# Every second round of a graph layer summed densely, and the node work of each round given its own place in a step

## The chip, the cores and the metric

One Trainium2 chip, one core. The metric is device time in microseconds (us) from one launch to its end, median of several runs.

## The reference

Four graph layers over 6250 nodes (128 features) and 206250 edges sorted by target node, each followed by a residual and a layer norm. The change is in the second layer, a graph convolution:

```python
x = fea @ Wlin.T + blin                       # then batch norm, leaky relu
h = x @ Wg.T
norm = dinv[src] * dinv[dst]                  # dinv = 1/sqrt(degree)
out = segment_sum(norm[:, None] * h[src], dst) + bg
return log_softmax(out, axis=1)
x = layernorm(x + out)                        # outside; then products for layer three
```

So for each target node the rows `h[src]` of its edges are added up. The third layer needs, for each edge, the scale of its relation (16 kinds, 8 heads); those rows are made during the second layer as well.

## The kernel before

**Rounds.** Edges lie in tiles of 128, 16 tiles to a round, 101 rounds (`NR`). A round's target nodes fit a window of 128 columns of the accumulator `acc1`, which `add_round` moves along.

**Two ways to sum a round.** A *gathered* round fetches its 2048 source rows with 16 indirect DMAs from GpSimd's queue (line 1389, buffers for eight slots of four tiles, which is two rounds), and TensorE multiplies each tile with a one-hot of its targets that VectorE made (`edge_onehot`, line 1643; `sum_tile`, line 1477). A *dense* round fetches nothing: the layer's whole table lies in SBUF as three bf16 pieces (`pieces`), in 49 blocks of 128 nodes. VectorE codes each edge as two one-hots (`edge_codes`, lines 1666 and 1667), TensorE multiplies them into a table of counts, source node by target slot (`build`, line 1491, 16 times in a round, into two PSUM banks in turn), ScalarE copies each into `counts` (`keep_counts`, line 1610), then 49 matmuls multiply counts and table (`dense_product`, line 1501), ScalarE copies the result (`zs`, line 1629) and `dense_sum` (line 1507, in the next step) spreads the slots over the window. `dense(i)` says which rounds are dense: of seven, numbers 1, 3 and 5; 43 in all, with 58 gathered.

**Steps.** A step is a gathered round `i` and, where round `i + 1` is dense, that round `d` beside it. Each engine runs a program written out in this order; semaphores join them. On TensorE a step is 16 tile sums with the count products between them, then the dense product. ScalarE copies ten counts, does the node work, copies six more, then waits for the dense product and copies it. VectorE has four slots, one for four tiles: the next gathered round's one-hots, the next dense round's codes, and in the first slot the previous dense round's sum; after the fourth the gathered round's sum, on which TensorE's next step waits.

**Node work.** Once all edges of a unit of 512 nodes are in, the unit goes through eight stages, one for each further round (`due`, `unit`): 0 transposes on TensorE and the layer's end on VectorE, up to a maximum; 1 exponentials and a logarithm on ScalarE, then residual and statistics on VectorE; 2 the root on ScalarE, scale and shift on VectorE; 3 the normalised rows on ScalarE (line 1582) and a small load; 4 transposes, their copy (line 1586) and type one-hots; 5 and 6 two products each (lines 1429 and 1430) and their copies (line 1594); 7 three stores (lines 1598 to 1600). Eleven units begin within the rounds, the first at rounds 11, 19, 27, 35, then 44, 52, 60, 68, then 77, 85, 93; two are left for after the last round.

**Relation rows.** For each pair of rounds SP loads the edges' kinds (line 1365), VectorE makes one-hots (`edge_types`, line 1649), TensorE multiplies them with the scales (`relation_rows`, line 1411, eight passes) and ScalarE keeps the product of each round (`keep_relations`, line 1553), and stores four rounds at a time (line 1556).

In the kernel before, the node stages and relation work of both rounds of a step (`rounds_of`: the dense round before it, and its own) have one place on each engine: on TensorE after the eighth tile, on ScalarE after the tenth count copy, on VectorE in the second slot. Which of two programs runs is read from the flag `close_i` (lines 433 to 439), which is set where no tile's targets span seven nodes or more.

Of the kernel before, what the change touches and what calls it, by code (L numbers as in the profile page):

```python
# [26 lines left out]
KT = 4  # L27
SLOTS = 4
ROUND = KT * SLOTS
NR = -(-E // (P * ROUND))  # L30
# [39 lines left out]
MD = ROUND * WD  # L70
NB = 49
CW = NB * WD
CYCLE, DENSE = 7, (1, 3, 5)
SPLIT = 32
DL0 = T * H2 - T // 2
MV0 = TW - NR
# [51 lines left out]
def build(nc, a, out):  # L128
    ctx = ExitStack()
    with ctx:  # L130
# [517 lines left out]
        STAGES = 9  # L648
# [664 lines left out]
        STAGES = 8  # L1313
# [8 lines left out]
        def before_step(n):  # L1322

            return steps[n - 1][1] if n else None

        def rounds_of(n):

            return [r for r in (before_step(n), steps[n][0]) if r is not None]

        def pieces(lo, hi):  # L1330
            return pieces_a[:, lo:hi] if hi <= SPLIT else pieces_b[:, lo - SPLIT:hi - SPLIT]

# [28 lines left out]
        with nc.Block() as block:  # L1361
# [38 lines left out]
            def _(pe):  # L1400
# [14 lines left out]
                def program(narrow):  # L1415
# [88 lines left out]
                    def dense_sum(dn):  # L1504
# [2 lines left out]
                            m = nc.tensor.matmul(slot_ps, zs[:, c * P:(c + 1) * P], slot_oh[:, dn % 2, :], start=c == 0, stop=c == 2)  # L1507
                        m.then_inc(summed, 1)

                    if not narrow:  # L1510
                        by_pairs(pe, wide_round)
                    else:
                        dn = 0
                        for n, (i, d) in enumerate(steps):
                            for s in range(ROUND):
                                sum_tile(n, i, s)
                                if d is not None:
                                    for q in range(s * KT // 3, min((s + 1) * KT // 3, ROUND)):
                                        build(dn, q)
                                if s == KT - 1 and before_step(n) is not None:  # L1520
                                    dense_sum(dn - 1)
                                if s == 2 * KT - 1:
                                    for r in rounds_of(n):
                                        if r % 2 == 0:
                                            relation_rows(r // 2)
                                        for u, k in due(r, STAGES):
                                            unit(u, k)
                            if d is not None:
                                dense_product(dn)
                                dn += 1  # L1530
# [5 lines left out]
            def _(act):  # L1536
# [22 lines left out]
                def program(narrow):  # L1559
                    def unit(u, k):  # L1560
                        at = nodes_of(u)
                        if k == 1:
                            act.wait_ge(top_ready, u + 1)
                            for j, t_ in enumerate(tiles_of(u)):
                                m = nc.scalar.activation(xst[:, u % 2, j * P:(j + 1) * P], by_node[:, t_, :], ACT.Exp, bias=nmx[:, t_:t_ + 1], accum_out=sums[:, t_:t_ + 1])
                            m.then_inc(logs, 1)
                            act.wait_ge(logs, 2 * u + 1)
                            nc.scalar.activation(sums[:, at], sums[:, at], ACT.Ln).then_inc(logs, 1)
                        if k == 2:
                            act.wait_ge(end_var, u + 1)  # L1570
                            nc.scalar.activation(w["rstd"][:, at], w["var"][:, at], ACT.Ln).then_inc(end_ln, 1)
                            act.wait_ge(end_ln, u + 1)
                            nc.scalar.activation(w["rstd"][:, at], w["rstd"][:, at], ACT.Exp, scale=-0.5).then_inc(end_rstd, 1)
                        if k == 3:
                            act.wait_ge(typed, u)
                            act.wait_ge(hp, 4)
                            for j in range(3):
                                act.dma_start(tyrow[32 * j:32 * j + NTYPE, 0:len(tiles_of(u)) * P],
                                              a["type_row"][0, columns_of(u)].partition_broadcast(NTYPE)).then_inc(tr_ld, 16)
                            act.wait_ge(end_scaled, u + 1)  # L1580
                            for t_ in tiles_of(u):
                                nc.scalar.activation(xn[:, t_, :], by_node[:, t_, :], ACT.Identity, scale=w["rstd"][:, t_:t_ + 1],
                                                     bias=w["shift"][:, t_:t_ + 1]).then_inc(end_x, 1)
                        if k == 4:
                            act.wait_ge(x_t, u + 1)
                            nc.scalar.copy(xst[:, u % 2, 0:len(tiles_of(u)) * P].rearrange("p (k f) -> p k f", f=P), by_tiles(bank_y, u)).then_inc(x_copied, 1)
                        if k in (5, 6):
                            for j, t_ in enumerate(tiles_of(u)):
                                if j // 2 != k - 5:
                                    continue  # L1590
                                if j == 0 and 0 < u < GROUPS4 - 1:
                                    act.wait_ge(stored, 48 * u)
                                act.wait_ge(kvq_mm, t_ + 1)
                                nc.scalar.copy(staging(u)[:, j, :], (bank_x, bank_y)[j % 2]).then_inc(kvq_copied, 1)
                        if k == 7:
                            act.wait_ge(kvq_copied, at.stop)
                            rows_ = staging(u)[:, 0:len(tiles_of(u)), :]
                            act.dma_start(kv_d[columns_of(u), :].rearrange("(t p) f -> p t f", p=P), rows_[:, :, 0:2 * P]).then_inc(stored, 16)
                            act.dma_start(q_d[columns_of(u), :].rearrange("(t p) f -> p t f", p=P), rows_[:, :, 2 * P:3 * P]).then_inc(stored, 16)
                            act.dma_start(skip_d[columns_of(u), :].rearrange("(t p) f -> p t f", p=P), rows_[:, :, 3 * P:4 * P]).then_inc(stored, 16)  # L1600

                    def keep_counts(dn, s):
                        q = dn * ROUND + s
                        if s == 0:
                            if dn:
                                act.wait_ge(dense_mm, dn)
                            else:
                                act.wait_ge(left_ready, 2 * GROUPS4)
                        act.wait_ge(built, q + 1)
                        nc.scalar.copy(counts[:, :, s * WD:(s + 1) * WD], build_ps[q % 2].rearrange("p (h d) -> p h d", d=WD)).then_inc(a_kept, 1)  # L1610

                    if not narrow:
                        for i in range(NR):
                            keep_relations(i)
                    else:
                        dn = 0
                        for n, (i, d) in enumerate(steps):
                            if d is not None:
                                for s in range(10):
                                    keep_counts(dn, s)  # L1620
                            for r in rounds_of(n):
                                keep_relations(r)
                                for u, k in due(r, STAGES):
                                    unit(u, k)
                            if d is not None:
                                for s in range(10, ROUND):
                                    keep_counts(dn, s)
                                act.wait_ge(dense_mm, dn + 1)
                                nc.scalar.copy(zs, dense_ps).then_inc(z_kept, 1)
                                dn += 1  # L1630
                    for u, k in rest(narrow):
                        unit(u, k)
# [8 lines left out]
            def _(dve):  # L1641
# [28 lines left out]
                def program(narrow):  # L1670
# [48 lines left out]
                    def add_round(i, part_):  # L1719
# [2 lines left out]
                        dve.wait_ge(acc_step, i + 8)  # L1722
                        dve.tensor_tensor(at, at, part_, ALU.add).then_inc(acc_step, 1)

                    e = Steps(dve, end_dve)
                    if not narrow:
                        by_pairs(dve, wide_round)
                    else:
# [3 lines left out]
                        for n, (i, d) in enumerate(steps):  # L1732
                            for b in range(SLOTS):
# [4 lines left out]
                                    add_round(before_step(n), slot_ps)  # L1738
                                if d is not None and dn + 1 < len(dense_rounds):
                                    edge_codes(dn + 1, b)  # L1740
                                if b == 1:
                                    for r in rounds_of(n):
                                        if r % 2 == 1 and r < NR - 1:
                                            edge_types(r // 2 + 1)
                                        for u, k in due(r, STAGES):
                                            unit(u, k)
                            add_round(i, PS[0][:, 0, 0:P])
                            if d is not None:
                                dn += 1
                    for u, k in rest(narrow):  # L1750
# [767 lines left out]
        STAGES = 8  # L2518
# [308 lines left out]
```

## Time and profile before

| | |
|---|---|
| median of 3 runs | 7688.36 us (7681.16 to 7693.24) |
| profiled execution | 7680.24 us, span 7678.4 us |
| mean granted TensorE clock | 0.754 |
| TensorE matmul, busy | 5170.1 us (67%) |
| VectorE, busy | 4906.2 us (64%) |
| ScalarE, busy | 2231.4 us (29%) |
| GpSimd, busy | 5485.8 us (71%) |
| gathers of the second layer | 924, 876 us busy |

The second layer's edge rounds lie between 2168 and 3395 us of the span. The shares are means over four layers with different limits, so only the rows of that stretch say what bounds it. The numbers of lines are those of the kernel before; 1.2 and 2.4 GHz are TensorE's two clock levels, and a granted clock of 0.50 in a stretch is the lower, 1.00 the higher.

### The profile page before, as it was taken

What the parts mean: (1) busy time and instruction counts of PE and PEld (TensorE: products, weight loads), DVE (VectorE), ACT (ScalarE), POOL (GpSimd) and SP (SyncE); (2) the same over time, 40 slices, a digit from 0 to 9 for tenths busy, and PEclk for the clock granted to TensorE, in tenths of its full rate; (3) what the DMA queues carried; (4) which work ended last, traced back from release to release, by engine and by line L of the source; (5) the groups of instructions that cost most, each with busy time, mean ns of one, the idle gap of its engine ahead of it and who ended that gap; (6) DMA issues with size and microseconds to landing.
All of it is one profiled execution on the core that took longest, in us unless ns stands there. A gap on an engine that the chain in (4) does not pass through costs nothing. (4 is left out here: it accounts for less than half of the span.)

```text
span 7678.4 us, 90142 instructions
## 1 busy us (share of the span) xinstructions
PE 5170.1 (67%) x27934; PEld 4148.3 (54%) x27934; DVE 4906.2 (64%) x11929; ACT 2231.4 (29%) x3727; POOL 5485.8 (71%) x5781
## 2 busy tenths in 40 slices
PE   3555555555657777766666666666478888788887
PEld 3545554555546665545555555555455555555554
DVE  6676767677665555547777777777745555555555
ACT  0011100011143333330000000000366666666665
POOL 5777777777657777747777777777357777777776
PEclk6666666666678888887777777777778888888888
DMA  6433334343322222235555555555222232222222
GB/s 190 115 112 113 114 111 115 110 115 110 95 67 75 79 79 79 77 87 178 166 165 164 165 164 165 165 164 163 70 75 74 74 77 74 75 75 74 75 75 61
DMA packets 378924, 841.24 MB, mean 110 GB/s; under 512 B 123085, under 2 KB 197920, under 8 KB 360448
## 3 DMA queue, kind: packets, MB, share of 16 engines
q0 software_dynamic: 210112, 491.75, 24.1%
q1 hardware_dynamic: 142698, 317.80, 12.8%
q10 hardware_dynamic: 25616, 25.61, 1.0%
q8 instruction: 243, 3.98, 0.2%
q14 instruction: 255, 2.09, 0.1%
HBM read 799.01 MB, written 35.72 MB: 109 GB/s over the span
## 5 line engine op out<-in xcount | busy, mean ns | idle before, releaser
L784 POOL DMA_INDIRECT PM<-gat_table,src_idx x1612 | 1530.3, 949 | 547.2 <-issue 482.2
L1929 POOL DMA_INDIRECT PM<-hgt_kv_table,src_idx x1612 | 1524.1, 945 | 555.4 <-issue 466.7
L2567 POOL DMA_INDIRECT TMP<-schnet_table,src_idx x1612 | 1534.6, 952 | 527.0 <-issue 490.0
L871 PE MATMUL ps<-PM 128*128 128x139 f32 x3232 | 763.9, 426 | 66.7 <-DVE PM L1029 66.5
L2689 DVE TENSOR_TENSOR PM<-ps,TMP 128x512 f32<-128x512 f32 x404 | 279.2, 691 | 826.3 <-issue 508.2
L2597 PE MATMUL ps<-PM 128*128 128x128 f32 x3232 | 548.2, 323 | 345.5 <-DVE PM L2692 237.8
L871 PEld LDWEIGHTS ps<-PM 128*128 128x128 f32 x3232 | 721.1, 319 | 73.1 <-DVE PM L1029 72.8
L2597 PEld LDWEIGHTS ps<-PM 128*128 128x128 f32 x3232 | 490.3, 232 | 392.6 <-issue 391.5
L1389 POOL DMA_INDIRECT PM<-gcn_table,src_idx x576 | 546.9, 949 | 190.9 <-issue 168.6
L1955 PE MATMUL ps<-TMP 128*128 128x128 f32 x3232 | 631.2, 358 | 33.4 <-DVE TMP L2037 22.3
L1972 PE MATMUL ps<-PM 128*128 128x136 f32 x3232 | 554.8, 328 | 83.3 <-issue 73.4
L1955 PEld LDWEIGHTS ps<-TMP 128*128 128x128 f32 x3232 | 561.1, 261 | 65.1 <-DVE TMP L2037 51.5
L1972 PEld LDWEIGHTS ps<-PM 128*128 128x128 f32 x3232 | 498.4, 229 | 132.4 <-issue 120.9
L2577 PE MATMUL ps<-PM,WA 50*128 50x512 f32 x808 | 537.0, 750 | 10.9 <-DMA PM<-in_attrT 10.9
L2584 PEld LDWEIGHTS ps<-WA,PM 128*128 128x128 f32 x3232 | 529.0, 232 | 17.7
L2057 DVE TENSOR_TENSOR TMP<-ps,PM 128x512 f32<-128x512 f32 x404 | 278.3, 689 | 389.5 <-DMA PM<-hgt_kv_table,src_idx 150.9
L2584 PE MATMUL ps<-WA,PM 128*128 128x128 f32 x3232 | 526.0, 316 | 0.0
L1389 POOL DMA_INDIRECT TMP<-gcn_table,src_idx x348 | 329.4, 947 | 226.8 <-issue 187.9
L1988 PE MATMUL ps<-ident,TMP 128*1 128x128 f32 x101 | 37.5, 371 | 646.0 <-DVE TMP L2107 646.0
L2692 DVE SCALAR_TENSOR_TENSOR PM<-iota_f,lr,TMP 128x128 f32<-128x128 f32 x1616 | 459.0, 345 | 0.0
L2666 ACT ACTIVATE PM<-ps,cols 128x1024 f32<-128x1024 f32 x202 | 224.8, 1113 | 754.3 <-PE ps L2577 754.3
L1643 DVE TENSOR_TENSOR TMP<-ps,lr 128x512 f32<-128x512 f32 x232 | 158.4, 686 | 423.4 <-PE ps L1477 420.7
(429 smaller groups left out, 9940.8 us busy)
## 6 DMA issues: line engine op xcount, KB each, us to landing
PM<-local_dst_row SPq DMA_DIRECT2D x101, 1024.0 KB
PM<-local_dst_row SPq DMA_DIRECT2D x202, 512.0 KB, 3.9
PM<-in_attrT SPq DMA_DIRECT2D x101, 400.0 KB
PM<-gat_table,src_idx POOLq DMA_INDIRECT x1612
PM<-hgt_kv_table,src_idx POOLq DMA_INDIRECT x1612
TMP<-schnet_table,src_idx POOLq DMA_INDIRECT x1612
PM<-in_rel_pack SPq DMA_DIRECT2D x51, 256.0 KB
PM<-gcn_table,src_idx POOLq DMA_INDIRECT x576
```

The costliest lines, as they stand in the source:

```text
L784: pool.indirect_dma_start(out=g[:, par, t, 0:TAB0], out_offset=None, in_=tab0_d, in_offset=bass.IndirectOffsetOnAxis(ap=src_idx[:, i * ROU ...
L871: m = nc.tensor.matmul(PS[1][:, par, 0:GW], o, row_, start=b + k == 0, stop=b + k == SLOTS + KT - 2)
L1389: pool.indirect_dma_start(out=g[m % DEEP][:, k, :], out_offset=None, in_=tab1_d, in_offset=bass.IndirectOffsetOnAxis(ap=src_idx[:, t:t + 1 ...
L1929: pool.indirect_dma_start(out=g[:, par, t, 0:2 * P], out_offset=None, in_=kv_d, in_offset=bass.IndirectOffsetOnAxis(ap=src_idx[:, i * ROUN ...
L1955: m = nc.tensor.matmul(q_ps[b % 2][:, k, :], ohT[:, b % 2, k * P:(k + 1) * P], window_of(narrow, qw, i, b, k), start=True, stop=True)
L1972: m = nc.tensor.matmul(sums_ps, o, row_, start=b % 2 == 0 and k == 0, stop=b % 2 == 1 and k == KT - 1)
L2567: pool.indirect_dma_start(out=g[:, b, k, :], out_offset=None, in_=tab3_d, in_offset=bass.IndirectOffsetOnAxis(ap=src_idx[:, (i * SLOTS + b ...
L2577: nc.tensor.matmul(zb[b], w1, attr[:, par, b * KT * P:(b + 1) * KT * P], start=True, stop=True).then_inc(z_mm, 1)
L2584: m = nc.tensor.matmul(wb[b % 2][:, k, :], soft[:, b % 2, k * P:(k + 1) * P], w2, start=False, stop=(k == KT - 1), skip_group_check=True)
L2597: m = nc.tensor.matmul(sb_[bank][:, c:c + P], msg[:, b % 2, k, :], oh[:, b % 2, k, :], start=start, stop=stop)
L2689: dve.tensor_tensor(msg[:, b % 2, :, :], wb[b % 2], g[:, b, :, :], ALU.mult).then_inc(msg_done, 1)
L2692: m = dve.scalar_tensor_tensor(oh[:, b % 2, k, :], iota_f[:, :], lr[:, t_], cw[:, t_].to_broadcast([P, P]), ALU.is_equal, ALU.mult)
```

## The change

`CYCLE, DENSE` become 2 and (1,): every odd round below 100 is dense (50), every even one gathered (51). The node work of a step gets two places. The dense round of the step before keeps the middle one (TensorE: after the eighth tile; ScalarE: after the tenth count copy; VectorE: second slot). The gathered round's goes to the end: TensorE after all tiles and ahead of the dense product, ScalarE after all count copies and ahead of the copy of the dense product, VectorE after the gathered round's sum. The relation one-hots of a pair of rounds, made in the middle of the step that multiplies them, are made at the end of the step before; their product goes from the middle to the end on TensorE.

```diff
-CYCLE, DENSE = 7, (1, 3, 5)
+CYCLE, DENSE = 2, (1,)
...
-        def rounds_of(n):
-
-            return [r for r in (before_step(n), steps[n][0]) if r is not None]
...
+                    def for_nodes(r):                          # TensorE
+                        if r % 2 == 0:
+                            relation_rows(r // 2)
+                        for u, k in due(r, STAGES):
+                            unit(u, k)
...
-                                if s == 2 * KT - 1:
-                                    for r in rounds_of(n):
-                                        if r % 2 == 0:
-                                            relation_rows(r // 2)
-                                        for u, k in due(r, STAGES):
-                                            unit(u, k)
+                                if s == 2 * KT - 1 and before_step(n) is not None:
+                                    for_nodes(before_step(n))
+                            for_nodes(i)
                             if d is not None:
                                 dense_product(dn)
...
+                    def for_nodes(r):                          # ScalarE
+                        keep_relations(r)
+                        for u, k in due(r, STAGES):
+                            unit(u, k)
...
-                            for r in rounds_of(n):
-                                keep_relations(r)
-                                for u, k in due(r, STAGES):
-                                    unit(u, k)
+                            if before_step(n) is not None:
+                                for_nodes(before_step(n))
                             if d is not None:
                                 for s in range(10, ROUND):
                                     keep_counts(dn, s)
+                            for_nodes(i)
+                            if d is not None:
                                 act.wait_ge(dense_mm, dn + 1)
                                 nc.scalar.copy(zs, dense_ps).then_inc(z_kept, 1)
...
+                    def for_nodes(r):                          # VectorE
+                        if r % 2 == 0 and r < NR - 1:
+                            edge_types(r // 2 + 1)
+                        for u, k in due(r, STAGES):
+                            unit(u, k)
...
-                                if b == 1:
-                                    for r in rounds_of(n):
-                                        if r % 2 == 1 and r < NR - 1:
-                                            edge_types(r // 2 + 1)
-                                        for u, k in due(r, STAGES):
-                                            unit(u, k)
+                                if b == 1 and before_step(n) is not None:
+                                    for_nodes(before_step(n))
                             add_round(i, PS[0][:, 0, 0:P])
+                            for_nodes(i)
```

## Rows read from the trace of the kernel before

**Rows 1.** Line of the gathers, whole trace: duration ns min/median/max; idle before (us, times)
```profile
...
L1389 POOL DMA_INDIRECT PM<-gcn_table,src_idx x576: 938/944/1435, 2183.4 to 3373.8; - x192
L1389 POOL DMA_INDIRECT TMP<-gcn_table,src_idx x348: 938/944/1442, 2168.3 to 3353.8; - x174
...
  PE ps L1477: 61.2, 41
...
```

**Rows 2.** Waits, 2205 to 3395 us: waiter <- waited for: us, times, longest
```profile
...
PE ps L1491 <- ACT AC L1610: 93.1, 75, 10.0
...
PE ps L1411 <- DVE PM L1649: 63.4, 19, 4.7
...
```

**Rows 3.** TensorE in order of time: start, us, line, operation, count [idle before <- releaser]
```profile
2205.18 0.47 PE L1491 MATMUL ps<-AC 128*128 128x343 bf16 x1 [23.88 <-DVE AC L1667]
...
2216.44 5.38 PE L1501 MATMUL ps<-xT,AC 128*112 128x384 bf16 x32 [0.30 <-PE ps L1477]
...
2241.22 5.38 PE L1501 MATMUL ps<-xT,AC 128*112 128x384 bf16 x32 [0.30 <-PE ps L1477]
...
2605.36 1.02 PE L1429 MATMUL ps<-WB,PM 128*128 128x512 f32 x2
...
2607.52 1.00 PE L1411 MATMUL ps<-PM 128*128 128x64 f32 x8
...
2623.00 5.38 PE L1501 MATMUL ps<-xT,AC 128*112 128x384 bf16 x32 [0.30 <-PE ps L1477]
...
2659.99 0.38 PE L1477 MATMUL ps<-TMP 128*128 128x128 f32 x2
...
2702.40 0.31 PE L1491 MATMUL ps<-AC 128*128 128x343 bf16 x1 [2.17 <-DVE AC L1667]
...
2706.27 5.39 PE L1501 MATMUL ps<-xT,AC 128*112 128x384 bf16 x32 [0.30 <-PE ps L1477]
...
2724.22 1.97 PE L1411 MATMUL ps<-PM 128*128 128x64 f32 x8 [4.52 <-DVE PM L1649]
...
3321.70 5.38 PE L1501 MATMUL ps<-xT,AC 128*112 128x384 bf16 x32 [0.30 <-PE ps L1477]
...
3348.77 5.38 PE L1501 MATMUL ps<-xT,AC 128*112 128x384 bf16 x32 [0.30 <-PE ps L1477]
...
3384.16 2.96 PE L1501 MATMUL ps<-PM,AC 128*112 128x384 bf16 x17
...
```

**Rows 4.** Busy us of each engine in a stretch, PEclk (granted clock), DMA share, GB/s
```profile
...
2702.90:2706.20 3.30, 3.07 (x14) 2.34 (x12) 2.61 (x3) 1.71 (x4) 2.67 (x3) 0.50 0.62 178
...
```

**Rows 5.** ScalarE in order of time
```profile
...
2619.39 2.89 ACT L1610 CAST AC<-ps 128x343 bf16<-128x343 f32 x6 [0.43 <-PE ps L1491]
...
2639.04 0.41 ACT L1565 ACTIVATE PM<-AC,asd 128x128 f32<-128x128 f32 x1
...
2640.70 1.28 ACT L1568 ACT_TABLE_LOAD   x1
...
2663.58 2.35 ACT L1610 CAST AC<-ps 128x343 bf16<-128x343 f32 x5 [0.54 <-PE ps L1491]
...
2667.39 1.65 ACT L1582 ACTIVATE xn<-AC,rows 128x128 f32<-128x128 f32 x4 [0.82 <-issue]
2668.94 0.27 ACT L1553 COPY PM<-ps 128x128 f32<-128x128 f32 x1
...
2701.68 3.07 ACT L1610 CAST AC<-ps 128x343 bf16<-128x343 f32 x6 [1.91 <-issue]
...
```

**Rows 6.** VectorE in order of time
```profile
...
2622.10 0.68 DVE L1685 TENSOR_TENSOR AC<-ps,xT 128x512 f32<-128x512 f32 x1
...
2626.65 0.69 DVE L1643 TENSOR_TENSOR TMP<-ps,lr 128x512 f32<-128x512 f32 x1
...
2632.04 0.27 DVE L1723 TENSOR_TENSOR AC<-AC,ps 128x128 f32 x1
...
2669.42 0.67 DVE L1649 TENSOR_TENSOR PM<-PM,ps 128x512 f32<-128x512 int32 x1
...
```

## What was predicted

> **What bounds the second layer now.** I read the gathers on GpSimd first, then the list of waits, then each engine in order of time. All 924 gathers of the layer stand in [rows 1]: the usual one is busy 0.944 us and about 0.30 us of issue follows, some 1.25 us each, so a round of 16 takes 20.0 us. Waiting for a free buffer makes up only 61.2 us of a layer that runs from TensorE's first count product at 2205.2 to the end of the last dense product at 3384.16 + 2.96 = 3387.1 [rows 3]: 1181.9 us. The 57 steps in it (43 with a dense round beside the gathered one, 14 without) average 20.7 us: GpSimd is within a few per cent of being the bound. TensorE is close behind. Its two largest waits for another engine [rows 2] are for ScalarE's copies of counts (93.1 us) and VectorE's relation one-hots (63.4 us in 19 waits). Where two dense steps follow each other, dense product to dense product takes 25.9 us (mean of 28 pairs; in [rows 3] the first, 2216.44 to 2241.22, is 24.8, the last, 3321.70 to 3348.77, 27.1); the steps without a dense round let TensorE catch up. So dropping gathers pays only as far as a dense step falls below 1181.9 / 50 = 23.6 us; that is the figure to work out.
>
> **What the change does to the amounts.** Dense rounds go from 43 to 50, gathered ones from 58 to 51. GpSimd loses 7 x 16 = 112 gathers, 7 x 20.0 = 140 us, and the seven short steps they feed vanish. VectorE makes 28 fewer edge one-hots and 28 more groups of codes; ScalarE 7 x 16 more count copies. The stretch becomes 50 dense steps in a row. Their floor is GpSimd's 20.0 us, 1000 us in all, a gain of 182 us. Now what TensorE needs, from the start of a step (t = 0).
>
> **A dense step without node work.** In the step that begins at 2659.99 [rows 3], ScalarE's tenth count copy ends at 2663.58 + 2.35 = 2665.93 [rows 5], t = 5.9. Then comes the kept relation row, 0.27 (2668.94 in [rows 5]), and six more copies, 2.89 [rows 5]: all counts at T = 9.1. TensorE's last four tiles end after that: in the step whose copies end at 2619.39 + 2.89 = 2622.28 the dense product starts at 2623.00, 0.7 later [rows 3, 5]. The relation product, so far hidden between the count products, now stands behind the tiles, in the open: 1.0 (row 2607.52). The 49 dense matmuls take 5.39 for 32 and 2.96 for 17, overlapping: 8.1. Step: 9.1 + 0.7 + 1.0 + 8.1 = 18.9 us. VectorE reaches the end of its second slot at 2669.42, t = 9.4, needs 5.4 for slots three and four (2626.65 to 2632.04) and 0.3 for the round sum [rows 6]: 15.1, so it is not last.
>
> **The relation one-hots.** They move from the second slot of the same step to the end of the step before. The 4.5 us wait at 2724.22 [rows 3], one of the 19, goes: TensorE will find the one-hots ready. The moved instruction waits for the relation product of its own step, done at t = 10.8; VectorE comes to it at 15.1, so nothing stands still. Behind it are the even round's node stage and the next step's first one-hot. SP's load of the next types hangs on it alone and moves with it, with a step of 20 us for it. So nothing is added, and if VectorE came early it would lose the difference. ScalarE's store of four relation rows stays in the middle of the step, every second one: the six copies at 2619.39 stand 0.43 behind it [rows 5]; 25 x 0.4 = 10 us.
>
> **The node stages.** Eleven units with eight stages, one per round, from round 11. Each step now does the odd round's stage in the middle and the even round's at its end, instead of both in the middle. At the end, ScalarE's work lies beside the dense product (8.1 us of cover; the copy of the dense sums and the next step's dense sum queue behind it). The longest, exponentials and logarithm, takes 2639.04 to 2640.70 + 1.28 = 2641.98 [rows 5] and the logarithm of four columns, say 0.2 more: 3.2; hidden, unless VectorE's maximum comes late. In the middle it delays the last six copies by its full length. A wait that long costs more than itself: after the 2.17 us wait at 2702.40 the granted clock is 0.50, the 1.2 GHz level [rows 4]; counts to dense product then takes 2704.75 to 2706.27 = 1.5 instead of 0.7, and a relation product 1.97 instead of 1.00 [rows 3, 5]. That is 0.8 to 1.8; I add 1.3. Stages by number:
> - 0: VectorE 2622.10 to 2626.65, 4.5 [rows 6]; TensorE some 0.5 (half a relation product). 1: ScalarE 3.2. 2: a table load like the 1.28 at 2640.70 and two short ones of 0.2: 1.7. 3: four of 1.65 in sum and 0.82 of issue: 2.5. 4: TensorE 0.5, a copy of 0.7 (the count copy's 0.47 by 512/343). 5 and 6: two products, 2605.36 to 2607.52, 2.2. 7: store issues 1.9 (before the copies at 2701.68).
>
> Seven units begin on an odd round. Their steps: stage 0 in the middle sets VectorE's path, 9.4 + 4.5 + 5.4 + 0.4 = 19.7; stage 2 in the middle, 18.9 + 1.7 + 1.3 = 21.9; stage 4 in the middle and 5 at the end, 18.9 + 0.7 + 2.2 = 21.8; stage 6 in the middle, 18.9 + 2.0 = 20.9 (its copies run beside its products). Sum 84.3 for four steps.
> Four units begin on an even round: stage 7 in the middle and the next stage 0 at the end, 18.9 + 1.9 + 1.3 + 0.5 = 22.6; stage 1 in the middle, 18.9 + 3.2 + 1.3 = 23.4; stage 3, then 4, 18.9 + 2.5 + 1.3 + 0.5 = 23.2; stage 5, then 6, 18.9 + 2.0 + 2.2 = 23.1. Sum 92.3.
> In all: first step as now, 2205.2 to 2224.5, 19.3; five without node work, 94.5; seven odd units, 7 x 84.3 - 20.9 = 569.2 (the last step has no dense round); one between, 19.4; four even ones, 4 x 92.3 - 0.5 = 368.7; stores 10. That is 1081 us, 21.6 a step. The gain is 1181.9 - 1081 = 101 us. The end of the layer, the last gathered round and two left-over units, has the same work as now. The profiled execution took 7680.2 us (span 7678.4), the median is 7688.4: 7688 - 101 = 7587 us.
>
> **Bounds.** Cold clock 0.8 or 1.8 in the 19 steps that have it: 10 us either way. If every middle stage were hidden, 20.0 a step: 7506. If ScalarE's middle stages cost twice their length (the list of waits shows one of 10.0), some 70 us are lost: 7657.
>
> **A page that speaks against it.** The gathers stay at 0.938 to 0.944 us in their lower half, with a longest of 1.44, while VectorE works beside them [rows 1]. The Trainium skill (SBUF — State Buffer, "SBUF: two separate sides") says that GpSimd cannot write a transfer's descriptors while VectorE holds the port the two share, in certain of its modes. By that rule the denser VectorE stretch would slow the gathers; the trace could agree only in the few longest, and the gain would shrink by rival 4's price.
>
> **Rivals.**
> 1. GpSimd stays the bound: 20.0 us a step, 7506. For it: the steps without node work take less, and two rounds of buffers average the rest. Against: seven of the eight steps with node work above are over 20, and two rounds of buffers are spent once. 0.12.
> 2. The gain is halved by VectorE: its late end of one step carries into the next, so that stages 0 and 1 come on top of TensorE's path (say 1 us a step): 7637. Against: 15.1 us of work leaves 4 us and more. 0.15.
> 3. Slower: odd stages in the middle hold the counts as both do now, and no step without a dense round is left to catch up. At the 25.9 of today's pairs, 50 steps take 1295, 113 longer: 7801. It decides from 23.6 us a step, 2.0 above my mean. For it: 93.1 us of waits on count copies. Against: 63.4 us of one-hot waits and the back-to-back chain of two stages go. 0.09.
> 4. Gathers slow down beside VectorE, all at 1.44 + 0.30: 27.9 a step, 1395, 213 longer, 7901; from 1.48 a gather it turns the sign. 0.02.
> That the changed kernel falls back to its other program is excluded: the flag for that (lines 433 to 439) is taken over all tiles, whatever rounds are dense. The forecast (20.6 to 22.4 a step, 7537 to 7626) has 0.62.
>
> **Numbers.** 7587; range 7510 to 7655, which takes in rival 1 and the doubled stages. A measurement here can tell about 0.2%, 15 us. Faster 0.86 (forecast, rivals 1 and 2, less a few shortfalls), within it 0.04, slower 0.10.
>
> **What would show it.** Right: 812 gathers; the one-hot wait gone from TensorE's list; dense products 19 to 23.5 us apart, wider in rounds 44 to 75; GpSimd's wait for TensorE grown past 61 us. Wrong: distances of 20.0 flat (rival 1), TensorE waiting for the round sum in most steps (rival 2), or 24 and more (rival 3).

## Result and the profile after

The changed kernel takes 7572.25 us (median; 7557.31 to 7574.73) against 7689.95 us before: ratio 0.9845, 95% interval 0.9828 to 0.9862, so 1.6% faster. The forecast was 7587 us. The profiled execution is 122.9 us shorter than that of before. From the first count product to the end of the last dense product the layer takes 2209.05 to 3271.48 = 1062.4 us instead of 1181.9: 119.5 us. From there to the third layer's first matmul it is 60.9 instead of 63.9 us; what is left is drift in other layers.

Of the kernel after, the gathers, then the busy times of the layer's stretch and of three shorter ones (TensorE, its weight loads, VectorE, ScalarE, GpSimd, granted clock, DMA share, GB/s), then the waits:

```profile
...
L1385 POOL DMA_INDIRECT PM<-gcn_table,src_idx x500: 938/944/1454, 2187.1 to 3231.2; - x167
L1385 POOL DMA_INDIRECT TMP<-gcn_table,src_idx x312: 938/944/1289, 2172.1 to 3246.2; - x156
...
  PE ps L1473: 67.2, 30
...
```

```profile
...
2209.00:3271.50 1062.50, 942.31 (x5758) 728.61 (x5759) 724.25 (x1262) 506.58 (x1188) 741.59 (x783) 0.96 0.28 78
2755.00:2760.50 5.50, 5.20 (x24) 4.42 (x24) 5.14 (x6) 1.68 (x4) 4.25 (x5) 0.50 0.32 89
...
2780.50:2782.00 1.50, 1.50 (x7) 1.10 (x6) 1.25 (x9) 1.21 (x3) 1.09 (x2) 0.50 0.17 44
...
3157.00:3161.00 4.00, 4.00 (x16) 3.20 (x16) 4.00 (x6) 1.40 (x4) 2.83 (x3) 0.50 0.23 66
...
```

```profile
...
PE ps L1487 <- ACT AC L1609: 84.2, 122, 3.6
...
PE ps L1407 <- PE ps L1473: 15.6, 51, 0.5
...
PE ps L1473 <- DVE AC L1727: 3.4, 8, 0.6
...
```

Of the kernel before, the layer's stretch, then a wait:

```profile
...
2205.00:3387.00 1182.00, 931.19 (x5484) 728.61 (x5485) 684.71 (x1206) 457.09 (x1069) 848.41 (x895) 0.89 0.27 76
...
```

```profile
...
PE ps L1477 <- DVE AC L1723: 52.1, 17, 9.3
...
```

812 gathers instead of the 924 of [rows 1], as long as before, and GpSimd waits 67.2 us for TensorE: it is not the bound. The 63.4 us for relation one-hots [rows 2] are gone; the relation product waits for its own engine only (15.6 us). The wait for ScalarE's counts is 84.2 us in 122 waits, but none is over 3.6 us, where one of 10.0 stood before. The round sum costs TensorE 3.4 us; in the kernel before it was 52.1 us in 17 waits, the longest 9.3, its third wait, which the prediction did not price. The three waits together fall from 208.6 to 87.6 us, 121.0 less, where the layer is 119.5 us shorter; TensorE's busy time in it hardly changes (931.2 and 942.3 us).

One step in which stage 1 stands in ScalarE's middle (TensorE, then ScalarE):

```profile
...
2769.49 0.38 PE L1473 MATMUL ps<-TMP,PM 128*128 128x128 f32 x2
...
2779.22 0.31 PE L1487 MATMUL ps<-AC 128*128 128x343 bf16 x1 [3.21 <-ACT AC L1609]
...
2781.16 1.85 PE L1473 MATMUL ps<-TMP,PM 128*128 128x128 f32 x8
2783.32 1.08 PE L1407 MATMUL ps<-PM 128*128 128x64 f32 x8 [0.30 <-PE ps L1473]
2784.23 5.36 PE L1497 MATMUL ps<-xT,AC 128*112 128x384 bf16 x32
...
2792.23 0.38 PE L1473 MATMUL ps<-TMP 128*128 128x128 f32 x2
...
```

```profile
...
2773.07 2.34 ACT L1609 CAST AC<-ps 128x343 bf16<-128x343 f32 x5 [0.54 <-PE ps L1487]
2775.29 0.28 ACT L1552 COPY PM<-ps 128x128 f32<-128x128 f32 x1
2775.44 0.41 ACT L1564 ACTIVATE PM<-AC,asd 128x128 f32<-128x128 f32 x1
...
2777.11 1.28 ACT L1567 ACT_TABLE_LOAD   x1
...
2778.52 1.55 ACT L1609 CAST AC<-ps 128x343 bf16<-128x343 f32 x3
...
```

The step runs from 2769.49 to 2792.23. TensorE stands still for 3.21 us before 2779.22, the time of ScalarE's exponentials and logarithm between the tenth count copy and the eleventh; the stop has the predicted length of 3.2. Behind it the granted clock is 0.50 (2780.50 to 2782.00 above) and the last eight tile sums take 1.85 us, where they take 1.07 at the higher clock (at 2273.46). By the relation product at 2783.32 the clock is back.

### The profile page after: what moved, and what is told of

Same layout as the page of the kernel before. It is cut to its first block and busy times, and to the rows that moved or that the text cites. A ratio compares the mean times of both kernels' runs of the same rounds, so it can differ in the third digit from the quotient of the medians.

```text
span 7555.5 us, 90758 instructions
## 1 busy us (share of the span) xinstructions
PE 5190.3 (69%) x28207; PEld 4151.1 (55%) x28207; DVE 4942.5 (65%) x11985; ACT 2280.6 (30%) x3846; POOL 5380.0 (71%) x5669
## 5 line engine op out<-in xcount | busy, mean ns | idle before, releaser
L1385 POOL DMA_INDIRECT PM<-gcn_table,src_idx x500 | 474.4, 949 | 186.8 <-issue 147.5
L1385 POOL DMA_INDIRECT TMP<-gcn_table,src_idx x312 | 295.3, 947 | 206.8 <-issue 178.8
L1609 ACT CAST AC<-ps 128x343 bf16<-128x343 f32 x800 | 366.1, 506 | 75.0 <-PE ps L1487 46.5
```

The source lines that it names most:

```text
L1385: pool.indirect_dma_start(out=g[m % DEEP][:, k, :], out_offset=None, in_=tab1_d, in_offset=bass.IndirectOffsetOnAxis(ap=src_idx[:, t:t + 1 ...
```

## Experiments

Times of a layer below are from the first count product to the end of the last dense product, as above.

**1. The cycle alone.** All of the old places, with

```diff
-CYCLE, DENSE = 7, (1, 3, 5)
+CYCLE, DENSE = 2, (1,)
```

> Only the cycle is changed: every odd round dense, node work and relation work of both rounds still in the one middle place. My theory (the places and the early one-hots are what brings a dense step below 23.6 us): in every step TensorE waits in its middle for VectorE's relation one-hots, 4.5 us as now, and both rounds' stages hold the counts; steps near the 25.9 us of today's pairs, some 1290 us for the 50, 7750 to 7810 us in all, slower than the kernel before. Rival (the dense share is the gain): near the changed kernel's 7572 us.

Measured: 7872.7 us, ratio 1.0229 (1.0212 to 1.0246): slower than before. The layer takes 1357.7 us, 27.2 a step.

```profile
...
POOL TMP L1389 <- PE ps L1477: 190.8, 48, 7.7
PE ps L1411 <- DVE PM L1649: 190.1, 49, 4.9
POOL PM L1389 <- PE ps L1477: 187.6, 47, 7.7
...
```

```profile
...
2210.00:3568.00 1358.00, 1043.97 (x5759) 803.82 (x5760) 725.12 (x1262) 510.77 (x1189) 741.60 (x783) 0.85 0.22 61
...
```

TensorE waits for the one-hots 49 times, 190.1 us; GpSimd in turn waits 378 us for TensorE; the granted clock is 0.85. More dense rounds by themselves lose some 176 us. That is rival 3, made real, and worse than the 1295 us of its price; the granted clock of the layer was 0.89 before.

**2. The places alone.** The changed kernel with the old cycle:

```diff
-CYCLE, DENSE = 2, (1,)
+CYCLE, DENSE = 7, (1, 3, 5)
```

> Only the places and the early one-hots are changed, the cycle stays at seven rounds with three dense. My theory: the waits for one-hots go, but GpSimd's 58 rounds of 20.0 us stand, so at most 1181.9 - 57 x 20.0 = 42 us are to be had, and 30 to 42 come: 7648 to 7660 us. Rival (the places alone are the gain): near 7572 us.

Measured: 7636.4 us, ratio 0.9925 (0.9908 to 0.9941); the layer 1124.5 us, 57.4 less than before.

```profile
...
L1385 POOL DMA_INDIRECT PM<-gcn_table,src_idx x576: 941/947/1387, 2189.6 to 3332.6; - x192
L1385 POOL DMA_INDIRECT TMP<-gcn_table,src_idx x348: 941/947/1413, 2174.5 to 3312.6; - x174
...
  PE ps L1473: 7.3, 24
...
```

```profile
...
PE ps L1473 <- DMA TMP<-gcn_table,src_idx: 50.9, 25, 6.6
...
PE ps L1473 <- DMA PM<-gcn_table,src_idx: 32.8, 19, 4.8
...
```

GpSimd now hardly waits (7.3 us) and TensorE waits 83.7 us for rows to arrive (50.9 and 32.8): with 58 gathered rounds GpSimd is the bound, as the theory said. The cap of 42 us was too low: the first gather starts at 2174.5 and TensorE's first count product at 2211.45, so GpSimd has 37 us of gathers, nearly two rounds, done by then, a head start that a stretch counted from TensorE's first product gets for nothing.

**3. The one-hots back in the middle of their step.** The product stays at the end.

```diff
-if r % 2 == 0 and r < NR - 1:
+if r % 2 == 1 and r < NR - 1:
     edge_types(r // 2 + 1)
```

> The changed kernel with the relation one-hots put back into VectorE's second slot of the step that multiplies them; their product stays at the step's end on TensorE. My theory: the product now comes at t = 10 of a step and VectorE has the one-hots at t = 9.4 + 0.6, so almost nothing is lost: within 15 us of 7572. Rival (the step ahead is what removed the wait): 50 waits of some 4 us, 7700 us or more.

Measured: 7587.85 us, ratio 0.9861 (0.9844 to 0.9877); the layer 1078.6 us, 16.2 more than the changed kernel. Slightly above what was expected, far below the rival. The product moved to the end waits for late one-hots only where VectorE is behind, for short times:

```profile
...
PEld ps L1407 <- DVE PM L1653: 10.2, 18, 1.2
```

**4. One-hots a step ahead, all else in the old places**, every second round dense:

```diff
-if r % 2 == 1 and r < NR - 1:
-    edge_types(r // 2 + 1)
 for u, k in due(r, STAGES):
     unit(u, k)
 ...
 add_round(i, PS[0][:, 0, 0:P])
+if i < NR - 1:
+    edge_types(i // 2 + 1)
```

> Every odd round dense and the relation one-hots made a step ahead, at the end of VectorE's step; the relation product and both rounds' node stages stay in the one middle place. It lies between the run with the cycle alone (1357.7 us for the 50 steps) and the changed kernel (1062.4 us) and splits their 295 us. Theory A (the one-hot wait is the larger part): the 49 waits of 190 us go and the clock comes back with them, 1110 to 1150 us, 7620 to 7665 us in all. Theory B (the back-to-back stages are the larger part): 1220 us or more, 7730 us or more.

Measured: 7750.6 us, ratio 1.007 (1.0053 to 1.0087); the layer 1231.7 us.

```profile
...
PE ps L1491 <- ACT AC L1610: 169.3, 95, 9.3
...
ACT PM L1565 <- DVEq L1696: 47.6, 8, 6.0
...
```

Theory B. Of the 295 us between the cycle alone and the changed kernel, the early one-hots, put in first, give 126, and the places, which take in the move of the relation product, 169. With both rounds' stages back to back ScalarE holds the counts for up to 9.3 us (169.3 in all). It waits itself for VectorE between one stage and the next: its exponentials wait 47.6 us in 8 waits (the row with DVEq, VectorE's instruction queue).

**5 and 6. A dose of ScalarE work, in the middle or at the end of each step:**

```diff
+for x in range(2):
+    nc.scalar.copy(spare, ones[:, :].unsqueeze(1).to_broadcast([P, 5, P])).then_inc(dosed, 1)
+    act.wait_ge(dosed, 2 * n + x + 1)
```

> The changed kernel with two copies of 128 x 640 to a spare tile added to ScalarE's middle place in every step, about 1.7 us in sum by the count copy's length. My theory: work in the middle delays the last six counts by its full length, so 50 x 1.7 = 85 us and something for the clock: 7650 to 7690 us. Rival (GpSimd or VectorE sets the pace and ScalarE has room): under 20 us more, 7590 us.

> The same two added copies at ScalarE's end place instead, after all count copies and ahead of the copy of the dense sums. My theory: they lie beside the dense product's 8.1 us and cost nothing: within 10 us of the changed kernel's 7572. Rival (ScalarE's total sets the pace): 50 x 1.7 = 85 us more, as in the middle.

Measured in the middle: 7674.85 us, the layer 1159.4 us, 97 us more than the changed kernel, 1.94 a step. At the end: 7574.3 us, the layer 1065.0 us, 2.6 more. The dose and the stop it makes, in the kernel that has it in the middle:

```profile
...
2621.34 2.35 ACT L1611 CAST AC<-ps 128x343 bf16<-128x343 f32 x5 [0.54 <-PE ps L1489]
2623.56 1.48 ACT L1628 CAST PM<-ones 128x640 bf16<-128x640 f32 x2
2625.07 0.28 ACT L1554 COPY PM<-ps 128x128 f32<-128x128 f32 x1
...
```

```profile
...
PE ps L1489 <- ACT AC L1611: 142.5, 124, 4.9
...
```

1.5 us of work costs 1.9 us a step between the counts, where the layer's granted clock is 0.92 instead of 0.96, and nothing behind them. ScalarE is busy for less than half of the layer (506.6 of 1062.5 us above): it is where its work stands that costs.

**7. ScalarE's stages 1, 2, 3 and 7 of the odd round to the end of the step:**

```diff
 if before_step(n) is not None:
-    for_nodes(before_step(n))
+    for_nodes(before_step(n), (0, 4, 5, 6), True)
 if d is not None:
     for s in range(10, ROUND):
         keep_counts(dn, s)
-for_nodes(i)
+if before_step(n) is not None:
+    for_nodes(before_step(n), (1, 2, 3, 7), False)
+for_nodes(i, range(STAGES), True)
```

Here the last argument says whether the relation row is kept; on VectorE stages 1 and 2 of that round go from the second slot to the third.

> The changed kernel with ScalarE's stages 1, 2, 3 and 7 of the odd round moved from the middle to the end of the step (VectorE's stages 1 and 2 of that round one slot later, in the third); 4, 5 and 6 stay in the middle. My theory: the three units that begin on an even round fall from 23.8 to about 21 us a step, the others lose some 2 us where stage 2 stood, and GpSimd's 20.0 us a round becomes the bound: 50 steps in about 1015 to 1030 us against 1062, 7525 to 7545 us. Rival (VectorE's chain takes over, since its stage 1 now waits for ScalarE's): no gain, 7565 us or more.

Measured: 7508.1 us, ratio 0.9758 (0.9742 to 0.9774); the layer 998.8 us, 63.6 less than the changed kernel, more than expected.

**8. The relation product back in TensorE's middle**, with the early one-hots; ScalarE keeps both rows at the end:

```diff
...
-if r % 2 == 0:
-    relation_rows(r // 2)
...
 if s == 2 * KT - 1:
+    relation_rows(i // 2)
     if before_step(n) is not None:
         for_nodes(before_step(n))
...
```

> As the run before, and the relation product moved back to TensorE's middle place with the early one-hots kept, both rows of it kept by ScalarE at the step's end. TensorE's open path falls by another 1.0 us a step and ScalarE's middle by 0.3 to 0.7. My theory: GpSimd's 20.0 us bounds by then, so 50 steps take 1000 to 1015 us, 7505 to 7525 us, and no more is to be had. Rival (TensorE still the bound): the full 50 x 1.3 = 65 us below the run before.

Measured: 7502.05 us, ratio 0.9749 (0.9733 to 0.9766): the best version, 2.5% faster than the kernel before and 1.0% faster than the changed one (0.9749 / 0.9845). The layer takes 990.3 us.

```profile
...
  PE ps L1473: 6.1, 20
...
```

```profile
...
2207.00:3197.40 990.40, 908.76 (x5758) 707.05 (x5759) 724.41 (x1263) 503.77 (x1189) 742.47 (x783) 1.00 0.28 84
...
```

GpSimd waits 6.1 us and TensorE's clock is whole. The layer gains 8.5 us over run 7, whose clock is 1.00 as well: near what I expected with GpSimd as the bound, and far from the rival's 65. The next run shows whether GpSimd is the cause. Why the rival's gain didn't come stands in a step without node work, on TensorE and then on ScalarE:

```profile
...
2249.11 1.02 PE L1407 MATMUL ps<-PM 128*128 128x64 f32 x8
...
2254.20 2.13 PE L1497 MATMUL ps<-xT,AC 128*112 128x384 bf16 x12 [0.30 <-PE ps L1473]
```

```profile
...
2247.46 2.34 ACT L1609 CAST AC<-ps 128x343 bf16<-128x343 f32 x5 [0.54 <-PE ps L1487]
2250.59 2.88 ACT L1609 CAST AC<-ps 128x343 bf16<-128x343 f32 x6 [0.78 <-PE ps L1487]
...
```

The product (2249.11, 1.02 long) stands between count products, and ScalarE's last six copies wait 0.78 us for TensorE at 2250.59. So the middle doesn't hide it; it delays the counts by most of its length instead of the dense product by all of it. The step is 18.34 us (2235.86 to 2254.20), where the changed kernel has 18.5 and 19.0.

**9. A quarter of the gathers left out of that version:**

```diff
-for k in range(KT):
+for k in range(KT if m < DEEP or not thin else KT - 1):
...
```

> As the run before, but from the third round on one gather in four is left out and TensorE multiplies the older rows in that place: a quarter of the gathered messages is left out. GpSimd's round falls to 15.0 us. My theory (GpSimd bounds the run before): the steps fall to TensorE's own 17.7 to 19.5 us, 50 steps in 920 to 970 us, 40 us or more below the run before. Rival (TensorE or VectorE bounds it): no change.

Measured: 7502.2 us; the layer 992.4 us. No change.

```profile
...
L1385 POOL DMA_INDIRECT PM<-gcn_table,src_idx x380: 938/944/1192, 2181.6 to 3152.9; - x190
...
  PE ps L1473: 248.5, 59
...
```

GpSimd now waits 248.5 us and nothing gets faster. So the version above is not bound by GpSimd. What is left is TensorE, busy for 908.8 of its 990.4 us, and the counts that it waits for; which share each has was not tried. Run 8 had my number for a wrong reason: the rival was right about the bound and wrong about what the product costs in the middle. That TensorE's steps came to GpSimd's 20 us a round is chance.

## Why the prediction came out as it did

**Right: a dense step is worked out from its rows.** Distances between the starts of dense products (50 in the kernel after, the first at 2219.71, the last at 3263.32), means by kind of step; the one step between odd and even units, forecast 19.4, measured 19.5, stands outside:

| stages in the step | steps | forecast | measured |
|---|---|---|---|
| none | 5 | 18.9, and 0.4 in every second | 18.5 and 19.0 |
| 0, then 1 | 8 | 19.7 | 19.0 |
| 2, then 3 | 8 | 21.9 | 21.6 |
| 4, then 5 | 8 | 21.8 | 21.9 |
| 6, then 7 | 7 | 20.9 | 20.7 |
| 1, then 2 | 3 | 23.4 | 23.4 |
| 3, then 4 | 3 | 23.2 | 24.4 |
| 5, then 6 | 3 | 23.1 | 23.4 |
| 7, then the next 0 (in the last of the three none) | 3 | 22.6 | 24.1 |

A ScalarE stage in the middle costs its length or more (the dose of 1.5 us costs 1.9), and the dense product covers one at the end: the doses of runs 5 and 6 show both. The relation product does stand in the open for its 1.0. A step without node work is 18.5, not 18.9, because the sum added rows that overlap. Of the step that begins at 2265.25, ScalarE, then TensorE:

```profile
...
2271.05 0.28 ACT L1552 COPY PM<-ps 128x128 f32<-128x128 f32 x1
2271.20 2.91 ACT L1609 CAST AC<-ps 128x343 bf16<-128x343 f32 x6
...
```

```profile
...
2275.74 5.36 PE L1497 MATMUL ps<-xT,AC 128*112 128x384 bf16 x32
...
```

The last six copies start before the relation row is done, so all counts are there at 2274.11, t = 8.9 instead of 9.1; the dense product starts 1.6 later instead of 1.7, and the next step begins 8.0 behind that, not 8.1. Nor is the product's place in the middle free, as the forecast had it for the kernel before: in run 8, where it stands there again, ScalarE's last copies wait 0.78 us.

**Wrong: one unit was counted on the wrong side.** The eighth unit begins at round 69, not at 68 as the text on the kernel has it, so eight units begin on an odd round and three on an even one. That is 92.3 - 84.3 = 8.0 us of the forecast's 1081.

**Where the other 10.6 us of the forecast's excess are.** With the units counted rightly the sum is 1073.1, against 1062.4. The steps of units that begin on an odd round take 644.7 instead of 653.5, those of the others 285.8 instead of 276.4: that the two misses cancel is luck. The rest, about 10, is what the forecast added for the relation stores. A store does cost 0.5 (19.0 against 18.5) and is in the measured steps, but all measured steps together come to the forecast's sum without that term, as the base step was 0.4 too long.

**Mis-sized: the price of the cold clock.** I added 1.3 us after every wait in the middle. Rows of the kernel after:

```profile
...
2988.78 0.31 PE L1487 MATMUL ps<-AC 128*128 128x343 bf16 x1 [2.34 <-ACT AC L1609]
...
2991.68 1.08 PE L1407 MATMUL ps<-PM 128*128 128x64 f32 x8 [0.30 <-PE ps L1473]
2992.59 5.36 PE L1497 MATMUL ps<-xT,AC 128*112 128x384 bf16 x32
...
```

```profile
...
2753.74 0.45 PE L1487 MATMUL ps<-AC 128*128 128x343 bf16 x1 [3.25 <-ACT AC L1609]
...
2758.05 1.94 PE L1407 MATMUL ps<-PM 128*128 128x64 f32 x8 [0.30 <-PE ps L1473]
...
2760.64 6.21 PE L1497 MATMUL ps<-xT,AC 128*112 128x384 bf16 x32
...
```

```profile
...
3153.16 0.31 PE L1487 MATMUL ps<-AC 128*128 128x343 bf16 x1 [2.34 <-ACT AC L1609]
...
3156.73 1.94 PE L1407 MATMUL ps<-PM 128*128 128x64 f32 x8 [0.30 <-PE ps L1473]
3158.47 6.96 PE L1497 MATMUL ps<-xT,AC 128*112 128x384 bf16 x32
...
```

After 2.34 us of waiting at 2988.78 (stage 2) the relation product takes 1.08, full speed, and nothing is lost. After 3.25 us (stage 7, with a store ahead of it) it takes 1.94, at a granted clock of 0.50 in the stretch shown above, and the dense product's first 32 matmuls take 6.21 instead of 5.36. But after the same 2.34 us in the same place at 3153.16 the clock falls too: 1.94 and 6.96, with 0.50 from 3157 to 3161. Of the eight stops of stage 2 (1.78 us, or 2.34 with a store), five cost only their own length. The other three cost 1.2, 3.1 and 3.1 us more, with the step after them: 7.4 in all, for which the term puts 8 x 1.3 = 10.4. In or right behind each of the nine stops of stages 1, 3 and 7 (3.21 to 3.63 us) the clock falls. There the rows of stages 3 and 7 are 1.2 and 1.5 above the forecast; 0.5 of that is the store, which falls on every one of these steps and which the forecast has in a term of its own, and how the rest divides between the clock and the stages' lengths is not shown. By the kernels: the granted clock of the layer is 0.85 with the cycle alone, 0.96 after the change, 1.00 in runs 7 and 8. The Trainium skill (TensorE: Matmul & The Clock Gate, "HAM oscillation — how this bites in real kernels") warns that waits inside a loop cost an array its clock; the trace agrees for all nine long stops and for three of the eight short ones.

**Wrong: GpSimd as the floor.** 1000 us for 50 steps was given as the least. Runs 7 and 8 went below it (998.8 and 990.3), and run 9 showed that GpSimd doesn't bind run 8. The floor left out the rounds, nearly two, that lie in buffers when TensorE starts.

**The rivals.** 1: not so, steps are not flat at 20.0. 2: not so, TensorE waits 3.4 us for the round sum; 15.1 us of VectorE work in a step left the room that was worked out. 3: not in the changed kernel, but it is what the cycle alone does (run 1), so the sign hung on the places, as the break-even of 23.6 us a step said. 4: not so, the usual gather takes 0.944 us as before. By the Trainium skill (SBUF — State Buffer, "SBUF: two separate sides") VectorE, in certain of its modes, holds the port that it shares with GpSimd and so keeps GpSimd from writing descriptors. The trace shows nothing of that in the usual gather, 0.944 to 0.947 us in every kernel here, and leaves open what made the few longest, up to 1.45.

**The one-hots.** TensorE does find them ready, but once the product stands at the step's end, making them a step ahead is worth 16 us (run 3). With the product in the middle it is worth 126 (runs 1 and 4): the two moves do the same job twice over, and with both the stop in the middle and the late one-hots gone, where the product stands is worth little (8.5 us, run 8 against run 7).

## What to carry to other kernels

Trading a queue's work for work on another engine pays only as far as the step that remains is shorter than the break-even, so work out that one figure and lay the step out from rows first. An engine that is busy for less than half the time can still set the pace where its side work stands between the copies that another engine waits for; put such work behind the last of them, beside the longest product. Rounds that lie in buffers when the consumer starts are a head start that a floor reckoned from one engine's rate must take off, and a floor is tested by making that engine faster and seeing whether anything moves.

## What the runs showed that was not expected

Stops of one length, before the same count product of a step, left the clock in different states: after 2.34 us at 2988.78 it stayed, after 2.34 us at 3153.16 it fell to 0.50. What made the difference is open. And the loss by the cycle alone was half again as large as its price (175.8 us for 113). The price came from pairs of dense steps in which not every step had a one-hot wait (19 in 57 steps), and the run has 49 in 50, 3.9 us each, at a clock of 0.85 instead of 0.89; how the excess divides between the two is not shown.
